# Attention edge loop: the ninth harmonic as one plain fp32 product on row halves, targets relative to their tile, rows turned two groups ahead

## The diff under test

- The ninth harmonic (`c` = 4 before) leaves the split. VectorE makes it first, in fp32, into `z_last`; rows 0 to 63 meet the k weights and rows 64 to 127 the v weights, both in fp32, as the first product of both banks (`last_part`). `high` of c = 4, `low` of c = 4 and its four fp32r products are gone.
- The targets are stored as their distance from the first target of the tile, and `pick` compares them with one column (`tensor_scalar`) where it compared two broadcast tensors (`tensor_tensor`). The table `node_of_part` is gone. `make_pick` of the attention loop stands before the last `low`.
- The rows of group g+2 are turned in group g, ahead of the sums, where those of g+1 were turned at the start of group g; GpSimd gathers one group earlier.

```diff
         def split_begin(*group):
+            make_last(*group)      # z_last[p] = xt[p] * sh[p][:, 4], then_inc(z_ready)
             make(*group, 0)
             make(*group, 1)
         def split_end(*group):
-            for c in range(KC - 2):
+            for c in range(KC - 3):
                 low(*group, c)
                 make(*group, c + 2)
-            low(*group, KC - 2)
+            low(*group, KC - 3)
...
+            def last_part(g, p):
+                pe.wait_ge(z_ready, KC * g + 1)
+                if not is_first(g, 0):
+                    pe.wait_ge(vw_ready, g)
+                nc.tensor.matmul(b_k[:], sb["L2_C_last"][0:D, :], z_last[p][0:D, :], start=True, stop=False)
+                nc.tensor.matmul(b_v[:], sb["L2_C_last"][D:P, :], z_last[p][D:P, :], start=True, stop=False)
...
             def body(g, n, p, next, front, back):      # TensorE
-                if next:
-                    prepare(*after(g, n, p))
                 if front:
+                    last_part(g, p)
                     split_product(b_k, "L2_Cqk", g, p, True).then_inc(k_ps, 1)
...
                 if next:
                     pick_q(*after(g, n, p))
+                if has_two(g):
+                    prepare(*in_two(g, n, p))
                 if back:
                     pe.wait_ge(vt_sb, 2 * g)
...
-                dve.tensor_tensor(pick[p][:], dst[p][:].rearrange("p (t e) -> p t e", t=TG),
-                                  sb["node_of_part"][:, bass.ds(TG * g, TG)].unsqueeze(2).to_broadcast([P, TG, P]),
+                dve.tensor_scalar(pick[p][:].rearrange("p t e -> p (t e)"), dst[p][:], sb["iota_col"][:, 0:1], None,
                                   ALU.is_equal).then_inc(pick_ready, 1)
...
                 if next:                                # VectorE
                     split_end(*after(g, n, p))
+                if has_two(g):
+                    make_pick(*in_two(g, n, p))
+                if next:
+                    low(*after(g, n, p), KC - 2)
                 if front:
                     dve.wait_ge(k_ps, g + 1)
                     dve.wait_ge(w_sb, 2 * g + 1)
                     dve.tensor_tensor(u[:], b_k[:], wk[:], ALU.mult).then_inc(kw_ready, 1)
-                if next:
-                    low(*after(g, n, p), KC - 1)
-                if front:
                     dve.wait_ge(q_ps, g + 1)
...
-                if has_two(g):
-                    make_pick(*in_two(g, n, p))
                 if front:
                     maxima(g, n, p)
...
-            with pool.Fori(0, G // 2 - 3) as n:
+            with pool.Fori(0, G // 2 - 4) as n:
                 add(2 * n + 1, 1)
                 fade(2 * n + 2, 0)
-                gather(2 * n + 6, n + 3, 0, False)
+                gather(2 * n + 7, n + 3, 1, False)
                 add(2 * n + 2, 0)
                 fade(2 * n + 3, 1)
-                gather(2 * n + 7, n + 3, 1, False)
+                gather(2 * n + 8, n + 4, 0, False)
```

More of the change, by code:

```diff
@@ L52 @@
 TP = -(-T // P) * P
+TPP = 8
 NG = (T - 1 + NWIN + (SLOTS - 1) * NWIN) // SLOTS
@@ L62 @@
 assert PADN >= NWIN * W and KEYS < 512 and GK * P <= 512
+assert T % TPP == 0 and T // TPP <= P
 assert PADN + P <= NP and PADN >= N and NC * CW == NP and CW <= 512
@@ L133, in setup @@
         line_cur = ph.sb("line_cur", [P, T], I32)
-        line_scaled = ph.sb("line_scaled", [P, T])
+        tile_dst = ph.sb("tile_dst", [T // TPP, TPP, P], I32)
+        tile_near = ph.sb("tile_near", [T // TPP, TPP, P])
         line_prev = ph.sb("line_prev", [P, T], I32)
@@ L138, in setup @@
         first_row = ph.sb("first_row", [P, P])
-        paths = {name: ph.sb(name, [P, KC, HD]) for name in ("L2_Cqk", "L2_Cv")}
+        paths = {name: ph.sb(name, [P, KC - 1, HD]) for name in ("L2_Cqk", "L2_Cv")}
         last_in, ones_set, ranged, chain, marked, counted, sized, rows_in, keyed, turned, copied, placed = (
@@ L173, in setup @@
             (sb["src_i"][:, 0:T], dram["src_tab"]), (sb["dst_i"][:], dram["dst_tab"]),
+            (tile_dst[:], dram["dst_line"].rearrange("(p k e) -> p k e", k=TPP, e=P)),
             (line_cur[:], dram["dst_line"].rearrange("(p t) -> p t", p=P)),
@@ L192, in setup @@
         loads.append((sb["L2_v_b2"][:], dram["L2_v_b2"].rearrange("(p a) -> p a", a=1)))
[L193 to L196, removed]
+        for name, half in (("L2_Cqk", slice(0, D)), ("L2_Cv", slice(D, P))):
+            loads.append((paths[name][:], dram[name][0:(KC - 1) * P, :].rearrange("(c p) o -> p c o", p=P)))
+            loads.append((sb["L2_C_last"][half, :], dram[name][(KC - 1) * P:, :]))
         loads.append((sb["L3_W_msg"][:, 0:D], dram["L3_W_msg"][0:D, :]))
@@ L209, in _ @@
             sp.wait_ge(scaled_done, 1)
-            sp.dma_start(dram["dst_scaled"].rearrange("(p t) -> p t", p=P), line_scaled[:]).then_inc(scaled_out, 16)
+            sp.dma_start(dram["dst_near"].rearrange("(p k e) -> p k e", k=TPP, e=P), tile_near[:]).then_inc(scaled_out, 16)
             sp.wait_ge(scaled_done, 3)
@@ L296, in _ @@
             pe.wait_ge(keyed, 2)
-            pe.wait_ge(tables_done, 5)
+            pe.wait_ge(tables_done, 3)
             for s in range(SLOTS):
@@ L383, in _ @@
                 dve.wait_ge(split, k + 1)
[L384 to L389, removed]
+                dve.tensor_tensor(sb[name + "_lo"][:], paths[name][:], sb[name + "_hi"][:].bitcast(F32), ALU.subtract)
+            dve.tensor_tensor(tile_near[:], tile_dst[:], tile_dst[:, :, 0:1].to_broadcast([T // TPP, TPP, P]),
+                              ALU.subtract).then_inc(scaled_done, 1)
             dve.tensor_tensor(line_step[:], line_prev[:], line_cur[:], ALU.subtract).then_inc(scaled_done, 1)
@@ L402, in _ @@
                                   ALU.subtract).then_inc(tables_done, 1)
-                dve.tensor_scalar(sb["node_of_part"][:, cols], key_flat[k][:, 0:half], sb["iota_col"][:, 0:1],
-                                  DST_SCALE, ALU.add, ALU.mult).then_inc(tables_done, 1)
             dve.wait_ge(rows_in, 16 * GK * SLOTS)
@@ L1169, in attention_loop @@
         z = ph.sb("z", [P, 2, GE])
-        z_hi = [ph.sb(f"z_hi{p}", [P, KC, GE], F32R) for p in two]
+        z_last = [ph.sb(f"z_last{p}", [P, GE]) for p in two]
+        z_hi = [ph.sb(f"z_hi{p}", [P, KC - 1, GE], F32R) for p in two]
         z_lo = [ph.sb(f"z_lo{p}", [P, KC - 1, GE], F32R) for p in two]
@@ L1263, in high @@
             def high(g, p, c):
-                act.wait_ge(z_ready, KC * g + c + 1)
+                act.wait_ge(z_ready, KC * g + c + 2)
                 nc.scalar.copy(z_hi[p][:, c, :], z[:, c % 2, :]).then_inc(high_sb, 1)
@@ L1284, in body @@
                     high(g + 1, q, 3)
-                    high(g + 1, q, 4)
                 if front:
@@ L1309, in first @@
                 high(g, p, 3)
-                high(g, p, 4)
                 take_rows(*after(g, n, p))
@@ L1346, in add @@
                 pool.wait_ge(sum_sb, 2 * (g + 1))
-                pool.wait_ge(low_ready, KC * (min(g + 4, G) if isinstance(g, int) else g + 4))
+                pool.wait_ge(low_ready, (KC - 1) * (min(g + 4, G) if isinstance(g, int) else g + 4))
                 for t in range(TG):
@@ L1362, in _ @@
             fade(0, 0)
+            gather(5, 2, 1, False)
             add(0, 0)
             fade(1, 1)
-            gather(5, 2, 1, False)
-            with pool.Fori(0, G // 2 - 3) as n:
+            gather(6, 3, 0, False)
+            with pool.Fori(0, G // 2 - 4) as n:
                 add(2 * n + 1, 1)
                 fade(2 * n + 2, 0)
-                gather(2 * n + 6, n + 3, 0, False)
+                gather(2 * n + 7, n + 3, 1, False)
                 add(2 * n + 2, 0)
                 fade(2 * n + 3, 1)
-                gather(2 * n + 7, n + 3, 1, False)
-            for g in range(G - 5, G - 1):
+                gather(2 * n + 8, n + 4, 0, False)
+            add(G - 7, 1)
+            fade(G - 6, 0)
+            gather(G - 1, G // 2 - 1, 1, False)
+            for g in range(G - 6, G - 1):
                 add(g, g % 2)
@@ L1383, in load @@
                     sp.wait_ge(pick_ready, g - 1)
-                sp.dma_start(dst[p][:], dram["dst_scaled"][bass.ds(g * GE, GE)].partition_broadcast(P)
+                sp.dma_start(dst[p][:], dram["dst_near"][bass.ds(g * GE, GE)].partition_broadcast(P)
                              ).then_inc(dst_in[p], 16)
@@ L1445, in split_product @@
                     if waits:
-                        pe.wait_ge(low_ready, KC * g + c + 1)
-                    nc.tensor.matmul(bank[:], hi[:, c, :], z_hi[p][:, c, :], start=(c == 0), stop=False)
+                        pe.wait_ge(low_ready, (KC - 1) * g + c + 1)
+                    nc.tensor.matmul(bank[:], hi[:, c, :], z_hi[p][:, c, :], start=False, stop=False)
                     nc.tensor.matmul(bank[:], lo[:, c, :], z_hi[p][:, c, :], start=False, stop=False)
[L1449 to L1453, removed]
```

(45 more changed lines are left out.)

## What the kernel has to compute

```python
def tensor_product(x_e, sh, w, C):            # C: [64, 9, 128]; sh: [E, 9]
    acc = sh[:, 0:1] * (x_e @ C[:, 0, :])
    for s in range(1, 9):
        acc = acc + sh[:, s:s + 1] * (x_e @ C[:, s, :])
    return acc * w
wk = mlp2(edge_features, k_w1, k_b1, k_w2, k_b2)
wv = mlp2(edge_features, v_w1, v_b1, v_w2, v_b2)
k = tensor_product(x[dst_rows], edge_sh, wk, Cqk)
v = tensor_product(x[dst_rows], edge_sh, wv, Cv)
attn = sum over each head of (q[target] * k)
ex = exp(attn - segment_max(attn))
upd = segment_sum(v * ex) / segment_sum(ex)
# layer 3: messages = relu([x[source], x[target]] @ W_msg + b_msg), segment_sum by target
```

## Where the time went without the edit

| | before |
|---|---|
| time, median of 3 runs | 5038.98 us (5038.35 to 5040.76) |
| profiled execution: its own time, its span | 5041.58 us, 5039.9 us |
| busy share of the span | PE 87%, VectorE 80%, ScalarE 51%, GpSimd 49% |
| attention, stretch 2000 to 3000 us: busy | PE 976.28, VectorE 932.52, ScalarE 706.71, GpSimd 586.01 us |
| the same stretch: granted clock, DMA share | 1.00, 0.80 |
| end of the kernel, 4000 to 5040 us (message loop): busy | PE 780.90, VectorE 531.36, GpSimd 740.96 us; clock 0.50, DMA share 0.41 |
| one 128x512 subtraction of `low` | 690 ns |
| landing of `attn_sh`, of `msg_dst` (the message loop's targets), from issue | 8.2 us, 3.3 us |

### Its profile

The page is one execution under the profiler, slowest core; times in us unless marked ns, Lnnn a source line. Parts: engine busy times, 40 slices in busy tenths (PEclk is TensorE's granted clock), DMA queues, the critical chain, the costliest instruction groups (busy, mean ns, idle before and its releaser), DMA issues. The chain is left out here.

```text
span 5039.9 us, 94426 instructions
## 1 busy us (share of the span) xinstructions
PE 4394.9 (87%) x21874; PEld 3156.2 (63%) x21874; DVE 4016.2 (80%) x9258; ACT 2576.2 (51%) x5924; POOL 2447.6 (49%) x2662
## 2 busy tenths in 40 slices
PE   4888869789999999999999999999998677777777
PEld 1322244467777777777777777777777566666665
DVE  9999955489999999999999999999994455555554
ACT  3777730067777777777777777777773100000000
POOL 1000000045555555655555556565552477777774
PEclk9999969699999999999999999999997555555555
DMA  3112108288877888788877888888782344444442
GB/s 83 77 76 96 83 28 326 81 188 179 178 178 178 179 177 180 178 178 179 178 179 179 179 180 180 179 181 180 180 180 50 79 103 102 102 103 103 102 103 64
DMA packets 576584, 719.35 MB, mean 143 GB/s; under 512 B 204518, under 2 KB 338726, under 8 KB 572582
## 3 DMA queue, kind: packets, MB, share of 16 engines
q1 hardware_dynamic: 517846, 634.65, 51.4%
q0 software_dynamic: 52288, 81.11, 7.9%
q10 hardware_dynamic: 6352, 2.48, 0.2%
HBM read 663.58 MB, written 54.36 MB: 142 GB/s over the span
## 5 line engine op out<-in xcount | busy, mean ns | idle before, releaser
L1352 POOL TENSOR_TENSOR acc_den<-acc_den,attn_sums 128x256 f32 x808 | 756.2, 936 | 770.3 <-DVE attn_z_hi L1553 608.8
L1325 POOL DMA_INDIRECT attn_rows<-x_twice,attn_idx x808 | 846.6, 1048 | 330.6 <-issue 290.1
L1696 POOL DMA_INDIRECT msg_rows<-a_rows,msg_idx x808 | 775.2, 959 | 365.4 <-issue 245.9
L1544 DVE TENSOR_TENSOR attn_z<-attn_xt,attn_sh 128x512 f32<-128x512 f32 x1010 | 681.4, 691 | 139.6 <-ACT attn_xt L1243 116.8
L1266 ACT CAST attn_z_hi<-attn_z 128x512 fp32r<-128x512 f32 x1010 | 607.1, 623 | 205.4 <-DVE attn_z L1544 198.0
L1734 PE MATMUL msg_at_dst<-msg_bwin,msg_pick 128*128 128x64 f32 x1616 | 397.5, 428 | 267.2 <-DVE msg_pick L1760 213.2
L1734 PEld LDWEIGHTS msg_at_dst<-msg_bwin,msg_pick 128*128 128x128 f32 x1616 | 359.7, 328 | 347.7 <-DVE msg_pick L1760 256.4
L1674 ACT ACTIVATE msg_msg<-msg_pre 128x256 f32<-128x256 f32 x202 | 84.2, 417 | 937.9 <-DVE msg_pre L1775 937.9
L1550 DVE TENSOR_TENSOR attn_z_lo<-attn_z,attn_z_hi 128x512 fp32r<-128x512 f32 x808 | 557.9, 690 | 0.2
L481 DVE TENSOR_SCALAR count_key_hot<-key_iota,key_tab 128x400 bf16<-128x400 f16 x1395 | 489.1, 351 | 0.1
L1354 POOL MEMSET acc_den<- 128x6656 f32 x1 | 5.6, 5645 | 960.9 <-POOLq L90 960.9
(11 more groups left out here) (294 smaller groups left out, 10690.4 us busy)
## 6 DMA issues: line engine op xcount, KB each, us to landing
attn_sh<-in_edge_sh SPq DMA_DIRECT2D x404, 640.0 KB, 8.2
attn_dst<-dst_scaled SPq DMA_DIRECT2D x202, 256.0 KB
attn_qwin<-q_rows SPq DMA_DIRECT2D x808, 64.0 KB, 7.9
attn_mask<-dst_step SPq DMA_DIRECT2D x202, 256.0 KB
msg_dst<-dst_scaled SPq DMA_DIRECT2D x202, 256.0 KB, 3.3
counts<-chunk SPq DMA_DIRECT2D x15, 3100.0 KB, 9.7
chunk_late<-counts SPq DMA_DIRECT2D x15, 3100.0 KB, 10.3
attn_feat<-in_edge_feat SPq DMA_DIRECT2D x404, 64.0 KB
```

Of the source, the lines that this page charges most:

```text
L1325: pool.indirect_dma_start(rows[p][:, t, :], None, dram["x_twice"], bass.IndirectOffsetOnAxis(ap=idx[p][:, t:t + 1], axis=0)).then_inc(rows ...
L1352: pool.tensor_tensor(window, window, sums[p][:, :, t, :], ALU.add).then_inc(added, 1)
L1544: dve.tensor_tensor(z[:, c % 2, :], xt[p][:], sh[p][:, c, :], ALU.mult).then_inc(z_ready, 1)
L1696: pool.indirect_dma_start(rows[p][:, t, :], None, dram["a_rows"], bass.IndirectOffsetOnAxis(ap=idx[p][:, t:t + 1], axis=0)).then_inc(rows_ ...
```

## Expected

The prediction took TensorE to bound the attention loop, with VectorE close behind: 0.48 - 0.04 = 0.44 us a group, 89 us over 202 groups, plus 1 to 2 us of setup; 5039 - 90 = 4949, stated as 4952 us, range 4905 to 5005.

## On the chip

Run time went down by 2.4%.

The kernel after takes 4921.88 us (median of 8 runs, 4916.37 to 4923.77) where the kernel before takes 5041.12 us (8 runs beside them): a ratio of 0.9761, 95% interval 0.9751 to 0.9772, so 119 us or 2.4% faster. The profiled execution took 4917.68 us, its span is 4916.0 us.

The account below looks back on a forecast made before the run.

Parts of the forecast that it names:

- the mechanism forecast: Attention loop: TensorE is the bound, busy 976 of 1,000 us, and the gain is in its waits.
- The forecast of 0.44 us a group: Attention loop: 0.48 us of TensorE waits gone less 0.04 us more work, 89 us over 202 groups.
- The step that failed: Attention loop: turning only moves; rows gathered a group earlier and VectorE 0.9 us shorter make TensorE's two waits vanish.
- The waits of TensorE: Attention loop: waits for gathered rows and `u` vanish, plus smaller gaps; 0.48 us a group in all.
- The wait for `u`: TensorE's weight load in the attention loop: 0.35 us a group, of which 0.2 us counted as real, vanishes.
- The wait for gathered rows: TensorE in the attention loop: 0.18 us a group, vanishes with rows gathered a group earlier.
- all such gaps: TensorE in the attention loop: another 0.1 us a group granted for smaller gaps at the start of a group.
- The work: TensorE in the attention loop: four fp32r products go, a pair of fp32 products comes; net 0.04 us more a group.
- the 0.92 forecast: TensorE in the attention loop: four fp32r products at a pitch of 0.23 us go, 0.92 us a group.
- the 0.96 us: TensorE in the attention loop: the new fp32 pair takes 0.96 us until the next product, like the MLP's second pair.
- The setup: Ahead of the loops: the setup saves 1 to 2 us.
- The way to slower that was named: Attention loop: targets land too late for the earlier `pick`, `u` about 0.6 us later, about 5160 us; chance of slower 0.07.

Follow-up runs that it names:

- the rows part alone: Kernel before, with only the turning of the rows moved ahead of the sums and the gathers one group earlier; 4922.5 us, ratio 0.9756.
- Without the rows part: Kernel after, but with the next group's rows turned at the start of the group and gathered as before; 5001.2 us, ratio 0.9911.

## Review

### Why the prediction was right, and where it was not

The kernel was forecast at 4952 us (4905 to 5005), about 90 us faster, and came out at 4921.9 us, 119 us faster, in the main through the mechanism forecast: TensorE is the bound of the attention loop and its waits leave, though its work rose more than forecast. The forecast of 0.44 us a group was measured as 0.6 us (13.91 to 13.32 us over 201 groups), the loop gave 119.5 of the 123.9 us between the two spans.

**The main cause** is the turning of the rows ahead of the sums together with the earlier gathers. With that part alone the kernel took 4922.5 us, the same as with the whole change (4921.9 us). Both halves are needed: with only the gathers earlier it took 4977.8 us. With only the turning moved it took 5285.5 us, since TensorE then stood 1.2 us a group waiting for rows asked for too late, and behind these waits its granted clock fell from 1.00 to 0.50, which cost an estimated 0.8 us a group more.

**The step that failed** is the one that let the turning "only move", at no gain, and expected TensorE's waits to vanish through earlier gathered rows and 0.9 us less VectorE work. Before, the engines stood in a ring: TensorE finished the sums, waited for the rows and turned them, ScalarE copied them, VectorE began the group late (0.55 us of waiting), so `u` was late, so TensorE's scores' product was late. Turning the rows two groups ahead cuts that ring with VectorE's work unchanged: with that part alone VectorE's wait for turned rows went from 38.8 us in 1,000 to none. The earlier gathers without it left VectorE 16.0 us of that wait and TensorE all of its wait for `u` (25.6 us).

**The ninth harmonic and the comparison brought nothing on top.** With the rows part alone VectorE is full (970 of 1,000 us busy, 13.29 us a group). The rest of the change takes about 0.9 us off VectorE, which then waits 0.81 us a group for the scores, and adds 0.33 us to TensorE, which is then full at 13.32 us where it would need about 13.0 without the plain pair. What VectorE saved, TensorE paid. The message loop was 10 us shorter than with the rows part alone, by as much as GpSimd's gathers were shorter (947 against 961 ns, 808 times), and the attention loop began 5 us later. Without the rows part, the plain ninth harmonic and the new `pick` did shorten the kernel, to 5001.2 us: the wait for `u` left (0.2 us in 1,000), while the wait for turned rows stayed (29.3 us).

**The terms of the sum.** Two terms were mis-sized, and their errors offset in part: the 0.44 us forecast for a group is nearer to the 0.6 measured than either term deserves, and that part is luck. The waits of TensorE were put at 0.48 us a group, and about 0.94 us left. The wait for `u` was counted at 0.2 us and was worth 0.39: 0.29 ahead of the scores' product and 0.10 behind its start, since the weights were then loaded with the product and not ahead of it. The wait for gathered rows was counted at 0.18 us, and the stretch around the turning gave 0.32. Another 0.19 us stood at the end of the v products, where TensorE waited for ScalarE's `wv`; the sum had 0.1 us for all such gaps. The work was put at +0.04 us and was +0.33 us: the four fp32r products cost 0.90 us, nearly the 0.92 forecast, but the fp32 pair on row halves cost 1.23 us and not 0.96. It takes 1.06 us from its start to the next product, and it starts 0.17 us later behind the second sums than a k product does there (0.98 against 0.81 us). Against the MLP's second pair of the same form, from which the forecast took the 0.96 us, the difference is in the first of its two passes: 0.54 us to the second where the MLP's takes 0.43, and the second takes 0.52 us in both. The MLP's second pair comes behind other products on row halves; this one comes behind products on all rows. The Trainium skill, page "TensorEngine Tiling (Array Packing)", section Key Properties, says that a change of the tiling mode drains TensorE; the 0.17 us in front and the 0.11 us in the first pass agree with that, and no run here isolates it. The setup was expected to save 1 to 2 us and costs about 5: the attention loop began at 1042.6 us where it had begun at 1037.2.

**The way to slower that was named**, targets landing too late for the earlier `pick`, did not come: in 202 groups `pick` waited for its targets once, 2.7 us, at the very start (before, once, 3.3 us). The danger lay beside it, in the rows: they would have been too late had the gathers not been moved as well.

### What to carry to other kernels

When two engines wait for each other in turn, look for the short operation that one engine does late in its order and that the other needs to begin; moving it a stage ahead was worth more here than the work removed, but its inputs must be asked for a stage earlier in the same edit. Once the ring is cut, the engine with the most work bounds the loop. Work taken from it brings little if the other engine, nearly as full, pays for it: here 0.9 us less on VectorE and 0.33 us more on TensorE left the group at 13.3 us. A new wait on TensorE should be priced with the clock that falls behind it. A wait that the profile calls "issue" should be measured from start to start against the same instructions where they run without a gap.

### What the runs showed of the hardware that was not expected

- A pair of fp32 products with 64 rows and 512 columns on the two row halves ran side by side (starts 2510.95 and 2510.96 us) and took 1.06 us together, 1.23 us with the later start behind full-row products. The four fp32r products with all 128 rows that it replaced took 0.90 us.
- A wait of TensorE for late rows was followed by a granted clock at its lower level (0.60, 0.50, 0.50, 0.69 in the four us behind a wait of 2.24 us), so that the stall cost an estimated 0.76 us a group on top of its own 1.24.
- A `tensor_scalar` of 128x512 fp32 takes 480 ns where the `tensor_tensor` takes 685, but its mean was 683 ns where it stood beside GpSimd's additions (0.47 to 0.92 us). The first one of the kernel after, begun at 1010.01 us inside GpSimd's memset of 5.64 us, took 2.54 us and ended 0.3 us behind the memset. GpSimd's additions took 931 ns on average with the rows part alone, which has the old place and form of `pick`, 822 with the new form, and 683 at the new place with either form. Over 600 us of the first of these, only additions beside `pick` or beside the subtraction of the maxima took longer than 0.74 us (up to 1.45); in the kernel after none runs beside these two. The Trainium skill, page "VectorE: DVE Perf Modes", section Mode 2×_2P, says that such a single-source operation on fp32 in SBUF uses both read ports and gives two elements a cycle, and `tensor_tensor` cannot; the medians agree in direction (480 against 685 ns).
- The mean time of GpSimd's gathers in the message loop differed between kernels with the same gathers, 946 to 985 ns over 800 us, and the loop with it, 1021.8 to 1049.6 us. Gathers beside which VectorE ran nothing took at most 0.95 us in each kernel looked at; the longer ones, up to 1.5 us, ran beside VectorE's one-hot comparison or its `pick`.
